# The order of expert loads, expert weight splits and attention weight splits in the last batch

## What was changed

SyncE issues the expert transfers of a pair after `load_pair` where they stood before the wait for the weight split. GpSimd splits the attention weights before it scales w2, and takes the low half of w2 one pair later.

```diff
             for p in range(1, PAIRS):
                 stack_heads(p, b)
-                load_experts(range(2 * p, min(2 + 2 * p, EXPERTS)))
                 if p + 2 < PAIRS:
                     wait(sp, "w_split", ATT, p, b)
                     load_pair(p + 2)
+                load_experts(range(2 * p, min(2 + 2 * p, EXPERTS)))
...
             for p in range(1, PAIRS):
                 split_next(BATCH - 1, p)
-                w2_high(p - 1)
-                w2_low(p - 1)
+                if p > 1:
+                    w2_low(p - 2)
                 if p + 1 < PAIRS:
                     split_weights(ATT, BATCH - 1, p)
+                w2_high(p - 1)
+            w2_low(PAIRS - 2)
             for e in range(PAIRS - 1, EXPERTS):
                 w2_high(e)
                 w2_low(e)
```

## The computation

```python
for (cw, cb, gw, gb), (_, _, s) in zip(conv_params, CONV_LAYERS):
    h = _block(h, cw, cb, gw, gb, s)          # conv, group norm, gelu
h = jnp.einsum('bfc,ec->bfe', jnp.transpose(h, (0, 2, 1)), pw) + pb
...
q = jnp.einsum('bqd,hdm->bqhm', x, W_Q) + b_Q     # k, v likewise; x is layernorm(h)
scores = jnp.einsum('bqhm,bkhm->bhqk', q, k) / jnp.sqrt(D_HEAD)
pattern = jax.nn.softmax(jnp.where(causal, scores, IGNORE), axis=-1)
z = jnp.einsum('bhqk,bkhm->bqhm', pattern, v)
h = h + jnp.einsum('bqhm,hmd->bqd', z, W_O) + b_O
...
for e in range(n_experts):                         # 8 experts, 192 -> 768 -> 192
    y = jax.nn.gelu(xt @ w1[e] + b1[e], approximate=False) @ w2[e] + b2[e]
    out = jnp.where((expert_idx == e)[:, None], y, out)
```

## Baseline

| what | value |
|---|---|
| time, median of 3 runs (1609.28 to 1621.11) | 1617.96 us |
| the profiled execution, its time | 1609.28 us |
| its span | 1607.5 us |
| the last attention, pairs 0 to 5 | about 1250 to 1402 us of the span |
| 1287 to 1312 us, one pair: PE busy, granted clock | 24.79 of 25.00 us, 1.00 |
| the same stretch: DVE, ACT, POOL busy | 14.31, 15.27, 17.45 us |
| TensorE reaches the q projection of the next pair | 1287.23 us, no idle time before it |
| the two scalings of `w2_high` | 4.37 us (1271.17 to 1275.54) |
| `w2_low` | 2.38 us |
| SyncE issues a pair's four expert transfers | 1274.97 to 1278.34 us, the last from 1277.01 |
| 1276 to 1284 us, with these in flight: DMA share, rate | 0.90, 243 GB/s |
| GpSimd after its last w2 split | idle 20.9 us, from 1397.9 us |

### Profiler output for the unedited kernel

The page is one execution under the profiler, slowest core; times in us unless marked ns, Lnnn a source line. Parts: engine busy times, 40 slices in busy tenths (PEclk is TensorE's granted clock), DMA queues, the critical chain, the costliest instruction groups (busy, mean ns, idle before and its releaser), DMA issues.

```text
span 1607.5 us, 29299 instructions
## 1 busy us (share of the span) xinstructions
PE 1416.6 (88%) x10191; PEld 978.7 (61%) x10192; DVE 1068.1 (66%) x2482; ACT 778.8 (48%) x1490; POOL 408.2 (25%) x425
## 2 busy tenths in 40 slices
PE   5987799998987799998987799999886899969997
PEld 3333378886433488884443588883433788856665
DVE  4988655557987555568896555659886555664553
ACT  1664355643654456525563565616643666532332
POOL 3000044513000244403000334302000576721222
PEclk8899899998998899997989999989998999979999
DMA  5997033210000122201000223200000643222221
GB/s 135 344 352 247 1 73 74 53 36 31 12 1 0 39 69 50 69 12 42 1 1 1 58 56 73 50 1 30 1 1 1 156 120 87 52 68 55 64 61 32
DMA packets 109553, 104.81 MB, mean 65 GB/s; under 512 B 51772, under 2 KB 99961, under 8 KB 109425
## 3 DMA queue, kind: packets, MB, share of 16 engines
q1 hardware_dynamic: 80210, 54.53, 14.1%
q10 hardware_dynamic: 25744, 39.62, 7.5%
q0 software_dynamic: 3472, 8.97, 1.6%
HBM read 28.78 MB, written 47.40 MB: 47 GB/s over the span
## 4 chain that ended last, share of the span: by engine, by line
PE 49%; DVE 28%; issue 10%; POOL 5%; ACT 4%; DMA 2%; SPq 2%; POOLq 0%; DVEq 0%; ACTq 0%
PE ps L1879 12%; DVE arena L1301 10%; PE ps L1929 8%; PE ps L1859 7%; DVE arena L1299 6%; PE ps L1869 6%; DVE bn L1458 4%; PE ps L1812 4%; PE ps L1973 3%; PE ps L1818 2%; DMA arena<-arena 2%; SPq L573 1%; POOL out L900 1%; ACT arena L1002 1%; POOL arena L797 1%
## 5 line engine op out<-in xcount | busy, mean ns | idle before, releaser
L1929 PE MATMUL ps<-arena,cwt 128*128 128x504 f16 (+2 forms) x1776 | 391.6, 381 | 40.8 <-DVE arena L1299 38.7
L1929 PEld LDWEIGHTS ps<-arena,cwt 128*128 128x128 f16 x1776 | 175.5, 102 | 257.1 <-DVE arena L1299 42.3
L1320 DVE TENSOR_REDUCE nmax<-ps 128x1 f32<-128x128 f32 (+5 forms) x288 | 173.5, 615 | 116.6 <-PE ps L1862 116.6
L1879 PE MATMUL ps<-arena 128*128 128x64 f32 (+2 forms) x2016 | 237.8, 270 | 2.6 <-DVE arena L1328 2.6
L1879 PEld LDWEIGHTS ps<-arena 128*128 128x128 f32 (+2 forms) x2016 | 229.9, 188 | 8.3 <-DVE arena L1328 4.2
L1301 DVE TENSOR_TENSOR arena<-arena 128x1008 f16<-128x1008 f32 (+4 forms) x200 | 227.1, 1136 | 6.9
L980 ACT ACTIVATE arena<-ps,nmax 128x128 f32<-128x128 f32 (+5 forms) x288 | 181.2, 630 | 58.9 <-DVE nmax L1320 56.3
L1328 DVE COPY arena<-ps 128x512 f32<-128x512 f32 (+4 forms) x288 | 152.1, 535 | 70.0 <-PE ps L1869 67.0
L1042 ACT ACTIVATE arena<-ps 128x1008 f32<-128x1008 f32 (+1 forms) x112 | 96.1, 866 | 179.8 <-PE ps L1929 179.8
L1859 PE MATMUL ps<-arena 128*128 128x512 f16 (+6 forms) x780 | 154.5, 310 | 19.2 <-DMA arena<-arena 10.4
L786 POOL TENSOR_TENSOR tmp<-tmp,neg_half 128x1 f32<-128x1 f32 x24 | 13.3, 553 | 545.4 <-DVE tmp L1202 545.4
(11 more groups left out here) (291 smaller groups left out, 2242.6 us busy)
## 6 DMA issues: line engine op xcount, KB each, us to landing
slot_scratch<-empty_slot ACTq DMA_DIRECT2D x1, 38692.5 KB, 119.9
arena<-arena SPq DMA_DIRECT2D x96, 187.5 KB, 3.0
arena<-arena SPq DMA_DIRECT2D x96, 93.8 KB, 2.4
arena<-in_L_ffn_w SPq DMA_DIRECT2D x16, 288.0 KB, 6.7
arena<-in_L_ffn_w SPq DMA_DIRECT2D x8, 576.0 KB, 7.5
arena<-slot_scratch SPq DMA_DIRECT2D x31, 96.5 KB, 1.9
arena<-slot_scratch SPq DMA_DIRECT2D x31, 96.0 KB, 1.9
xa<-in_x POOLq DMA_DIRECT2D x4, 468.8 KB, 4.7
```

Source lines behind the costliest of these rows:

```text
L1320: v.reduce_max(nmax[0:m, k:k + 1], banks_at(("S", p, k))[0:m, 0:128 * i + m], AX.X, negate=True).then_inc(S["smax_done"], 1)
L1879: last = t.matmul(bank_at(BANKS[job][0])[0:m, 0:DH], probt[(STEPS * p + k) % PROBTS][0:kk, c, 0:m], vt[0:kk, c, DH * hh:DH * hh + DH], sta ...
L1929: last = t.matmul(bank(g, k)[:, 0:c * PITCH].rearrange("p (r c) -> p r c", c=PITCH), cwt[layer][:, w, tap, :], parts[x][:, f:f + 2 * c - 1 ...
```

## On the chip

Slower: a run takes 1.2% more time than it did.

| kernel | median, us | runs, lowest to highest | ratio to before, 95% interval |
|---|---|---|---|
| before | 1618.47 | 4, 1609.28 to 1621.11 | |
| changed | 1636.88 | 4, 1634.67 to 1638.73 | 1.0121 [1.0086, 1.0157] |

The change makes the kernel slower by 1.2%, 18.4 us in the medians. The profiled execution of the changed kernel took 1636.38 us (span 1634.6 us), 27.1 us more than the profiled one of before (1609.28 us), which was the fastest of its four. Lines of the changed kernel behind the diff are two higher: L1861 is the score line L1859 of before.

What follows compares the result with a forecast made beforehand. TensorE was taken to set the pace in pairs 2 to 5 of the last attention. Three stalls of 2.8 us, 8.4 us together, on about 1618 us gave 1626 us, slower by 0.5%, range 1613 to 1636 us.

Steps and rivals of the forecast that it cites:

- the sum: Last attention: TensorE stalls of 2.8 us ahead of pairs 2, 3 and 4, 3 x 2.8 = 8.4 us.
- GpSimd's part: GpSimd's two scalings moved behind the weight split end at 1290.1, q/k split now starts at 1290.06: 0.1 us lost at most.
- Where and how often: TensorE stands still ahead of pairs 2, 3 and 4, nothing gives it back; pairs 1 and 5 as before.
- The stall's size: Stacked keys land at 1301.2 to 1303.5 in place of 1300.0 us; TensorE waits 1.2 to 3.5 us, say 2.8.
- The term that was too small: SyncE's queue: the last 576 KB of experts goes out at 1293.7 and lands after 7.5 us, at 1301.2.
- The step that failed: TensorE ahead of pairs 2, 3 and 4: each stall counted as its own length, 2.8 us, 8.4 us together.
- The way to no loss: SyncE's queue: experts have passed when keys are issued at 1296.2, or transfers interleave; keys land as now, time stays 1618 us.

## Looking back

### Why the prediction was wrong

The prediction was 1626 us, slower by 0.5% (8 us), in a range up to 1636 us. The measured time is 1636.88 us against 1618.47 us before. That TensorE would wait for the keys held; the sum was less than half of the loss, because the wait was sized too small and because the fall of the clock behind it was left out. In the profiled executions the three pairs lost 21.85 us: 8.4 us as forecast, 4.4 us by which the stalls were longer, and 9.1 us beyond the stalls.

The main cause of the 18.4 us is SyncE's order. The 1.77 MB of expert weights are issued between the attention weights and the stacking of the next pair's keys, so they are in flight when the keys are wanted: TensorE had run out of work at 1304.80 us, the last expert transfer landed at 1307.4 us and the keys at 1309.05 us. With only this part of the change the kernel took 1641.78 us; with only GpSimd's part 1617.54 us against 1618.25 us before. With the same loads put ahead of the nine weight transfers, behind the same wait, it took 1616.26 us, and with one expert of each two left behind the weights 1616.45 us.

- **GpSimd's part: right.** It was said to cost 0.1 us at most and to gain nothing. The split of q and k starts at 1290.07 us against 1290.06, once 4.84 us are taken off by which the profiled execution of the changed kernel was later already.
- **Where and how often: right.** TensorE has new waits ahead of pairs 2, 3 and 4 and nowhere else, and nothing gives it back: the three pairs took 96.47 us in place of 74.62 us.
- **The stall's size: too small.** Said were 1.2 to 3.5 us, and 2.8 us in the sum. Measured were 4.38, 3.19 and 5.22 us, 12.8 us in place of 8.4. The k stacking was issued as forecast, but with the offset taken off the keys landed at 1304.2 us where the forecast had 1303.5 at the latest. The term that was too small is the last expert transfer. The forecast gave it the median of 7.5 us to landing, so 1301.2 us; it took 9.2 us and landed at 1302.5. The last key transfer landed 1.7 us behind it, inside the 2.3 us that were allowed. Nor did the transfers land in a row, as the forecast put them: both query transfers and the first key transfer were in before the last expert transfer. From 1300 to 1309 us the DMA engines were 98% busy at 255 GB/s, and the next head's stacking was issued into the same stretch, from 1302.19 us; the forecast left it out. Whether that is what made the landing late was not tried.
- **The step that failed: the clock was left out.** The forecast counted a stall as its own length. Behind two of the three stalls the granted clock was 0.54 and 0.50, against 1.00 in that stage before, and the pairs lost 4.1 and 4.4 us beyond the stall; the pair between them lost 0.5 us beyond its stall. With unused matmuls in place of the whole idle time the clock stayed at 1.00 and the three pairs lost 14.75 us in place of 21.85; these matmuls alone are busy for 5.34 us in each pair. That kernel took 1633.63 us, too near to the 1636.88 us for the medians to tell the two apart: the clock's share is read from the traces. With SyncE's part alone the clock fell behind all three stalls, and the pairs lost 25.9 us with stalls of 12.6 us.
- **The way to no loss** was that the experts have passed by the time the keys are issued, 4.5 us after the first expert, or that the queue's transfers interleave and the keys land as before. The experts didn't pass: the last one landed 6.3 us after that issue. They had passed with a gap of 10.5 us. With one expert of each two its last transfer landed 1.4 us after the issue of the keys, and still nothing was lost. As to the other way, the transfers overlapped in part, but the keys were late all the same.

On the queue, the Trainium skill ("DMA: Bandwidth & Descriptors", section "Queues, rings and completion order") says that each of the 16 DMA engines consumes the descriptors of one issuing engine in ring order. The traces fit that: the last key transfer landed 7.50 us after issue behind the experts, and the key transfers of that stacking 2.6 to 3.2 us after it without them. They don't show the order itself, since the first key transfer landed at 1306.7 us, before the last expert's 1307.4. Whether the order on the queue or the shared bandwidth delays the keys was not tried.

On the clock, the Trainium skill ("TensorE: Matmul & The Clock Gate", section "Part 1: The HAM clock gate") says that the clock has two levels and that activity releases the throttle. The runs here agree: 0.50 to 0.54 behind idle time, 1.00 once matmuls filled it.

### What to carry to other kernels

A bulk load with time to spare belongs where no transfer on the same queue is wanted before the bulk has landed. Ask of each place on a queue what is issued next, how soon, and how much slack its reader has; here 5.9 us earlier behind the same wait was enough. And where TensorE works without a break at full clock, a stall is to be priced with what may follow it: here 3.2 to 5.2 us of idle time cost 7.5 to 9.6 us in five cases of six, in the changed kernel and in the one with SyncE's part alone.

### What the runs showed of the hardware

The length of the idle time alone doesn't say whether the clock falls. It fell behind stalls of 3.23, 4.38, 4.55, 4.84 and 5.22 us and stayed up behind one of 3.19 us. It also fell behind 2.50 us that followed 14 unused matmuls, and stayed up behind 0.47 and 1.07 us after as many. One fall cost a pair 4.1 to 4.5 us beyond the stall in the changed kernel and in the run with SyncE's part alone, and 4.3 us or so with the 14 matmuls (9.94 us less their 3.19 and the 2.50 of idle time). What decides between 3.19 and 3.23 us stays open.

Transfers issued later on one queue can land earlier: in the changed kernel the first key transfer of 187.5 KB, issued at 1301.05 us, landed at 1306.7 us, and the 576 KB issued at 1298.16 us landed at 1307.4 us.
